# A fused attention and expert kernel: activations transposed in 32x32 blocks by VectorE after a regrouping by DMA, in place of TensorE transposes

**Trace summary.** How to read it: one execution, slowest core, us unless ns; L and a number is a source line. 1 busy time by engine, 2 the same in 40 slices (tenths; PEclk the granted TensorE clock), 3 DMA queues, 4 the chain that set the end, 5 groups by cost and what they waited for, 6 DMA issues and landing times.

```text
span 2136.2 us, 37482 instructions
## 1 busy us (share of the span) xinstructions
PE 2081.8 (97%) x15707; PEld 1684.0 (79%) x15707; DVE 1105.8 (52%) x1664; ACT 670.1 (31%) x1035; POOL 518.4 (24%) x308
## 2 busy tenths in 40 slices
PE   7999999999999999988899999999999999999997
PEld 5877777777777888866688888888888888888886
DVE  6665666666667777667643534344333443334211
ACT  3333323223334343332333232233232322324221
POOL 2333333333332333344011112111121111201111
PEclk9999999999999999999899999999999999999999
DMA  6211223233232101111333233232331423314211
GB/s 207 77 59 62 80 80 106 80 98 122 82 102 81 44 37 41 60 61 60 126 91 86 73 79 89 52 95 59 88 89 45 112 59 70 97 49 100 58 20 20
DMA packets 68485, 165.44 MB, mean 77 GB/s; under 512 B 5648, under 2 KB 6032, under 8 KB 68368
## 3 DMA queue, kind: packets, MB, share of 16 engines
q1 hardware_dynamic: 54032, 130.24, 18.8%
q0 software_dynamic: 14336, 33.56, 8.8%
HBM read 112.40 MB, written 51.38 MB: 77 GB/s over the span
## 4 chain that ended last, share of the span: by engine, by line
PE 51%; DVE 0%; POOL 0%; ACT 0%; issue 0%; POOLq 0%
PE ps_e L57 17%; PE ps_e L58 16%; PE ps_e L59 16%; PE ps_e L1664 1%; PE ps_e L139 1%; POOL out_rows L1568 0%; DVE xgt_lo L1734 0%; ACT x_res L1636 0%; DVE w_lo L1729 0%; ACT w_hi L1604 0%; POOLq L1567 0%
## 5 line engine op out<-in xcount | busy, mean ns | idle before, releaser
L57 PE MATMUL ps_e<-xgt_hi,w_hi 128*128 128x512 f32 x1024 | 404.3, 395 | 2.8 <-DVE xgt_lo L1734 2.8
L59 PE MATMUL ps_e<-xgt_hi,w_lo 128*128 128x512 f32 x1024 | 399.1, 390 | 0.0
L58 PE MATMUL ps_e<-xgt_lo,w_hi 128*128 128x512 f32 x1024 | 398.9, 390 | 0.0
L1754 DVE TENSOR_TENSOR hm<-ps_e,silu 128x512 f32<-128x512 f32 x128 | 88.5, 692 | 531.9 <-PE ps_e L59 531.2
L57 PEld LDWEIGHTS ps_e<-xgt_hi,w_hi 128*128 128x128 f32 x1024 | 192.6, 188 | 41.0 <-DVE xgt_lo L1734 3.0
L59 PEld LDWEIGHTS ps_e<-xgt_hi,w_lo 128*128 128x128 f32 x1024 | 192.5, 188 | 40.7
L168 POOL DMA_INDIRECT x_in<-xn_rows,idx x64 | 75.9, 1186 | 612.1 <-DVE idx L160 303.8
L58 PEld LDWEIGHTS ps_e<-xgt_lo,w_hi 128*128 128x128 f32 x1024 | 192.8, 188 | 37.9
L449 POOL TENSOR_TENSOR pn_sb<-p_sb,s_rec 128x1024 f32<-128x1024 f32 x64 | 122.3, 1911 | 390.0 <-DVE s_rec L1120 389.9
L57 PE MATMUL ps<-xt_hi,wqk_hi 128*128 128x512 f32 x512 | 211.3, 413 | 0.0
L1624 ACT ACTIVATE h_hi<-hm 128x512 fp32r<-128x512 f32 x128 | 81.0, 632 | 392.3 <-DVE hm L1754 389.4
(11 more groups left out here) (176 smaller groups left out, 3602.6 us busy)
## 6 DMA issues: line engine op xcount, KB each, us to landing
xn<-in_w SPq DMA_DIRECT2D x48, 512.0 KB, 3.6
raw<-in_w SPq DMA_DIRECT2D x48, 512.0 KB
x_res<-in_x SPq DMA_DIRECT2D x16, 1024.0 KB, 5.6
out_rows<-x_res SPq DMA_DIRECT2D x16, 1024.0 KB, 4.2
xn_rows<-xn SPq DMA_DIRECT2D x11, 1024.0 KB, 5.1
x_in<-in_x SPq DMA_DIRECT2D x10, 1024.0 KB, 7.7
x_f<-in_x SPq DMA_DIRECT2D x5, 1024.0 KB, 5.3
xn_rows<-x_f SPq DMA_DIRECT2D x5, 1024.0 KB, 10.1
```

Source lines behind the costliest of these rows:

```text
L57: nc.tensor.matmul(out, w_hi, x_hi, start=start, stop=False)
L58: nc.tensor.matmul(out, w_hi, x_lo, start=False, stop=False)
L59: return nc.tensor.matmul(out, w_lo, x_hi, start=False, stop=stop)
L1754: v.tensor_tensor(hm[:, m % 2, :], ps[:, 2 * (m % 2) + 1, :], silu[:, m % 2, :], ALU.mult).then_inc(hm_ready, 1)
```

**Starting point.**

- median of 3 runs: 2139.42 us (2135.58 to 2139.76)
- profiled execution: 2137.95 us, span 2136.2 us
- TensorE matmul (PE) busy: 2081.8 us, 97%
- VectorE (DVE) busy: 1105.8 us, 52%
- ScalarE (ACT) busy: 670.1 us, 31%
- GpSimd (POOL) busy: 518.4 us, 24%
- window 0 to 40 us: PE busy 26.44 us, DMA share 0.73
- window 420 to 540 us: PE busy 118.78 us, DVE 80.77, POOL 40.71, DMA share 0.34
- window 1400 to 2000 us: PE busy 600.00 us, DVE 231.16, DMA share 0.32
- DMA queue q1: 54032 packets, 130.24 MB, 18.8% of 16 engines' span

**Reference program.**

```python
def reference(x, qkv_w, qkv_b, proj_w, proj_b, rel_bias, Wg, W1, W2, W3):
    # x (2, 4096, 512); 16 heads of 32, windows of 64 rows; 8 experts, hidden 1024
    xn = (x - mean(x)) / sqrt(var(x) + 1e-5)

    # attention in windows
    q, k, v = split(xn @ qkv_w + qkv_b)
    attn = softmax(q @ k.T / sqrt(32) + relative_bias)
    a = (attn @ v) @ proj_w + proj_b

    # experts choose rows: capacity 8192 / 8 = 1024 rows each
    rows = xn.reshape(8192, 512)
    top_vals, token_idx = top_k((rows @ Wg.T).T, 1024)
    token_w = softmax(top_vals)
    xg = rows[token_idx]
    y = (silu(xg @ W1.T) * (xg @ W3.T)) @ W2.T * token_w
    f = zeros_like(rows).at[token_idx].add(y)

    return x + a + f
```

**Change tried.** The TensorE transposes of both stages are replaced, except that of the first chunk. A full transpose is made of two moves: 32-row quadrants are regrouped between partitions by DMA, and each 32x32 block is then transposed by VectorE. In the first stage the normalised rows are written with their columns in quadrant order, stored to DRAM, and loaded back by four transfers with packets of 512 bytes (`load_back`); VectorE transposes the blocks into `xt_plain`, ScalarE makes `xt_hi`, and GpSimd (formerly VectorE) makes `xt_lo`. The row tiles and the transposed tiles exist in two alternating sets; `x_f` is a tile of its own in the shared part. The gate of a chunk takes the unsplit float32 values: four matmuls in place of eight, and it moves into the middle of the chunk before. The first chunk keeps TensorE's transpose and stores its rows in quadrant order by 16 transfers with pieces of 128 bytes (`keep_first`). In the second stage 16 transfers inside SBUF regroup the gathered rows from `x_in` to `xn` (`spread`), with packets of 512 bytes, and VectorE transposes in place. The loop over chunks 1 to 4 is written out, and rows are worked ahead by 7 chunks in place of 6. The host program is unchanged.

```diff
-        self.x_in, self.x_res, self.xn = (sb(n, [P, TT, C]) for n in ("x_in", "x_res", "xn"))
-        self.hot_b = self.xn[:, 0:2, :].bitcast(BF16).rearrange("p a (t b) -> p a t b", b=P)
-
-        self.raw = [self.xn[:, 2:4, :].rearrange("p a b -> p (a b)"), sb("raw", [P, 1024])[:, :]]
+        self.rows_at = [nc.sbuf_base, nc.sbuf_base + 4 * TT * C]
+        self.x_in, self.xn, self.x_res, self.x_f = (sb(n, [P, TT, C]) for n in ("x_in", "xn", "x_res", "x_f"))
+        self.hot_b = self.x_f[:, 0:2, :].bitcast(BF16).rearrange("p a (t b) -> p a t b", b=P)
...
+def by_quadrant(row):
+
+    return row.rearrange("p (i k c) -> p k i c", i=NQ, k=KC)
+
+
+def by_tile(row):
+
+    return row.rearrange("p (k i c) -> p k i c", i=NQ, k=KC)
+
+
+def in_blocks(rows):
+
+    return rows.rearrange("p t n -> p (t n)").rearrange("p (b k c) -> p b k c", k=KC, c=QD)
...
+def spread(nc, sp, k):
+
+
+    rows = k.xn[:, :, :].rearrange("p t n -> p (t n)").rearrange("p (t a n) -> p t a n", t=TT, a=NQ)
+    for a in range(NQ):
+        for i in range(NQ):
+            sp.dma_start(rows[QD * i:QD * (i + 1), :, a, :],
+                         k.x_in[QD * a:QD * (a + 1), :, KC * QD * i:KC * QD * (i + 1)]).then_inc(k.xs_in, 16)
+
+
+SPREAD = 16 * NQ * NQ
...
+        rows = (lists.x_in, lists.xn)
+        plain_at = [nc.sbuf_base + 4 * KC * T * i for i in range(2)]
+        xt_plain = [sb(f"xt_plain_{i}", [P, KC, T]) for i in range(2)]
+        xt_hi, xt_lo = ([nc.alloc_sbuf_tensor_at(f"{n}_{i}", [P, KC, T], F32R, offset=at[i]) for i in range(2)]
+                        for n, at in (("xt_hi", lists.rows_at), ("xt_lo", plain_at)))
...
+            def keep_first():
+
+                sp.wait_ge(xn_ready, TT)
+                for t in range(TT):
+                    for i in range(NQ):
+                        sp.dma_start(by_quadrant(d["xn"][0, :, t, :])[:, :, i, :], by_tile(xt_f[:, t, :])[:, :, i, :]).then_inc(xn0_stored, 16)
+
             def keep_xn(c):
 
                 sp.wait_ge(xn_ready, TT * (c + 1))
-                sp.dma_start(d["xn"][c], xn[:, :, :]).then_inc(xn_stored, 16)
+                sp.dma_start(d["xn"][c], xt_plain[c % 2][:, :, :]).then_inc(xn_stored, 16)
+
+            def load_back(c):
+
+                if c < FAR:
+                    sp.wait_ge(xn_stored, 16 * c)
+                else:
+                    sp.wait_ge(xnf_stored, 16 * (c - FAR + 1))
+                    sp.wait_ge(k_mm, G * (c - 1))
+                for i in range(NQ):
+                    sp.dma_start(rows[c % 2][QD * i:QD * (i + 1), :, :].rearrange("p t n -> p (t n)").rearrange("p (b e) -> p b e", e=KC * QD),
+                                 d["xn_quads"][c, i]).then_inc(xn_back, 16)
...
-                sp.dma_start(x_in[:, :, :], d["x"][c]).then_inc(x_loaded, 16)
+                if c >= 2:
+                    sp.wait_ge(k_mm, G * (c - 1))
+                sp.dma_start(rows[c % 2][:, :, :], d["x"][c]).then_inc(x_loaded, 16)
...
+            for c in range(NCH - 1):
+                n, j = c + 1, c + LEAD
+                if c >= 1 and n < FAR:
+                    load_x(n)
+                if FAR < j <= NCH:
+                    load_back_ahead(j - 1)
                 if c == HUNT:
                     load_terms()
-                if c + 1 < FAR:
-                    keep_xn(c + 1)
-                else:
-                    load_xn_back(c + 1)
-                if c + 2 < FAR:
-                    load_x(c + 2)
-                store_out(c - 1)
-                load_res(c)
-                if c + LEAD < NCH:
-                    keep_xn_ahead(c + LEAD)
-                if c + LEAD + 1 < NCH:
-                    sp.wait_ge(xnf_stored, 16 * (c + LEAD - FAR + 1))
-                    load_x_ahead(c + LEAD + 1)
-
-            sp.wait_ge(xt_mm, KC * NCH)
+                if n < FAR:
+                    keep_xn(n)
+                load_back(n)
+                if c == 1:
+                    sp.wait_ge(xn0_stored, 16 * TT * NQ)
+                    load_x_ahead(FAR)
+                if FAR < j < NCH:
+                    load_x_ahead(j)
+                if n < FAR:
+                    keep_scores(n)
+                if FAR < j <= NCH:
+                    keep_scores_ahead(j - 1)
+                if c >= 1:
+                    store_out(c - 1)
+                    load_res(c)
+                if FAR <= j < NCH:
+                    keep_xn_ahead(j)
+
+            sp.wait_ge(lists.list_step, 1)
             for u in range(2):
                 sp.dma_start(lists.raw[u], d["w13"][0, u]).then_inc(lists.w_in[u], 16)
             store_out(NCH - 2)
             load_res(NCH - 1)
+            sp.wait_ge(lists.xg_in, 16 * TT)
+            sp.wait_ge(k_mm, G * NCH)
+            spread(nc, sp, lists)
             store_out(NCH - 1)
...
+            def xt_lo_part(c):
+                if c < FAR:
+                    pool.wait_ge(gate_mm, c + 1)
+                for k in range(KC):
+                    pool.wait_ge(xt_hi_ready, KC * c + k + 1)
+                    nc.gpsimd.tensor_tensor(xt_lo[c % 2][:, k, :], xt_plain[c % 2][:, k, :], xt_hi[c % 2][:, k, :].bitcast(F32),
+                                            ALU.subtract).then_inc(xt_ready, 1)
...
             def xt_hi_part(c):
+                act.wait_ge(turned, KC * c)
                 for k in range(KC):
-                    act.wait_ge(xt_mm, KC * c + k + 1)
-                    nc.scalar.activation(xt_hi[:, k, :], ps[:, X_BANK[k], :], ACT.Copy).then_inc(xt_hi_ready, 1)
+                    nc.scalar.activation(xt_hi[c % 2][:, k, :], xt_plain[c % 2][:, k, :], ACT.Copy).then_inc(xt_hi_ready, 1)
...
-            def xt(c):
-
-                if isinstance(c, int) and c >= FAR:
-                    pe.wait_ge(xn_back, 16 * (c - FAR + 1))
-                else:
-                    pe.wait_ge(xn_ready, TT * (c + 1))
+            def first_xt():
+
+                pe.wait_ge(xn_ready, TT)
                 for k in range(KC):
-
-                    if not isinstance(c, int) or c >= 1:
-                        if k == 0:
-                            pe.wait_ge(o_ready, G * (c - 1) + 1)
-                        elif k == 1 and (not isinstance(c, int) or c >= 2):
-                            pe.wait_ge(out_ready, TT * (c - 1))
-                        elif k == 2:
-                            pe.wait_ge(q_ready, G * c)
-                        elif k == 3:
-                            pe.wait_ge(k_ready, G * c)
                     for t in range(TT):
-                        i = nc.tensor.transpose(ps[:, X_BANK[k], P * t:P * (t + 1)], xn[:, t, P * k:P * (k + 1)], ident[:, :])
+                        i = nc.tensor.transpose(ps[:, X_BANK[k], P * t:P * (t + 1)], xt_f[:, t, P * k:P * (k + 1)], ident[:, :])
                     i.then_inc(xt_mm, 1)
 
-            def gate(c):
-
-
-                pe.wait_ge(xt_ready, KC * (c + 1))
+            def first_gate():
+
+
+                pe.wait_ge(xt_ready, KC)
                 for k in range(0, KC, 2):
                     for j in range(4):
-                        x_part = (xt_hi, xt_lo)[j % 2][:, k + j // 2, :].bitcast(F32)
-                        i = nc.tensor.matmul(ps[32 * j:32 * (j + 1), G_BANK, :], wg[:, k + j // 2, :], x_part,
+                        x_part = (xt_hi, xt_lo)[j % 2][0][:, k + j // 2, :].bitcast(F32)
+                        i = nc.tensor.matmul(ps[32 * j:32 * (j + 1), G0_BANK, :], wg[:, k + j // 2, :], x_part,
                                              start=(k == 0), stop=(k == KC - 2))
                 i.then_inc(gate_mm, 1)
 
-            def xt_ahead(j, k):
-                if k == 0:
-                    pe.wait_ge(xnf_ready, TT * (j - FAR + 1))
-                    pe.wait_ge(out_ready, TT * (j - LEAD))
-                elif k == 1:
-                    pe.wait_ge(s_ready, G * (j - LEAD) + 3)
-                elif k == 3:
-                    pe.wait_ge(xtf_ready, KC * (j - FAR) + 1)
-                for t in range(TT):
-                    i = nc.tensor.transpose(ps[:, F_BANK[k], P * t:P * (t + 1)], x_f[:, t, P * k:P * (k + 1)], ident[:, :])
-                i.then_inc(xtf_mm, 1)
+            def gate(c):
+
+
+                pe.wait_ge(turned, KC * c)
+                if c >= 2:
+                    pe.wait_ge(out_ready, TT * (c - 2) + 2)
+                for k in range(KC):
+                    i = nc.tensor.matmul(ps[32 * k:32 * (k + 1), G_BANK, :], wg[:, k, :], xt_plain[c % 2][:, k, :], start=True, stop=True)
+                i.then_inc(gate_mm, 1)
 
             def gate_ahead(j):
-                pe.wait_ge(xtf_ready, KC * (j - FAR + 1))
-                pe.wait_ge(s_ready, G * (j - LEAD + 1))
+                pe.wait_ge(turned_f, KC * (j - FAR + 1))
+                pe.wait_ge(out_ready, TT * (j - LEAD) + 3)
                 for k in range(KC):
                     i = nc.tensor.matmul(ps[32 * k:32 * (k + 1), GF_BANK, :], wg[:, k, :], xt_f[:, k, :], start=True, stop=True)
                 i.then_inc(gatef_mm, 1)
...
```

(199 more changed lines are left out.)

158 lines of the change are left out of this document (67 added, 91 removed).

**Outcome.** Faster: a run takes 2.8% less time than it did.

The changed kernel takes 2080.66 us (median of 4 runs, 2073.18 to 2082.87) against 2139.31 us of the kernel before (4 runs, 2135.58 to 2139.76). The ratio is 0.9723, with a 95% interval of 0.9697 to 0.9750: 58.65 us less. The profiled execution took 2073.18 us, with a span of 2071.4 us.

A forecast was written before the change was run, and what follows sets the result against it. The prediction took TensorE, busy for 97% of the span, to set the time. From 2139 us it took 77 us of removed TensorE work and added 18 us of allowances: 2080 us, between 2063 and 2110.

The forecast's parts named there:

- The second stage, 29 us: Second stage: 15 blocks of 16 transposes leave TensorE, 29 us saved; the sixteenth, at the stage's start, goes to VectorE.
- The first stage, 48 us of work: First stage: 20 transpose blocks leave TensorE, 39 us, and half the gate's matmuls in 10 chunks, 9 us.
- Loss at the start, 10 us: First chunks: 8192 pieces of 128 bytes delay chunk 1's store and reload, for which its gate waits; 10 us allowed.
- Loss in the other chunks, 5 us of short waits at the gate: Chunks after the first ones: TensorE waits briefly at the gate; 5 us allowed in all.
- The change of stage, 3 us: Boundary between first and second stage: 3 us added to the time.
- VectorE's transposes, estimated at 0.7 to 1.2 us: VectorE gains four block transposes per chunk and half, 0.7 to 1.2 us each; it was expected to have room.
- The allowances of 18 us: Whole kernel: 18 us set against the saving, for the stage boundary (3), first chunks (10) and other gate waits (5).
- The way to slower: Store, reload, VectorE and GpSimd miss each chunk's middle by 5 us or more: 2157 us; slower had chance 0.05.

**Why the prediction was right, and where its steps were not.**

**The main cause.** The kernel is 58.65 us faster because 35 blocks of 16 transposes (priced at 1.95 us each) and half of ten gates (0.9 us each) left the program of TensorE, which sets the pace. The prediction said so. With 15 blocks of unused transposes put back in the second stage alone, the changed kernel took 2107.27 in place of the 2079.06 us that it takes in a second measurement, and one expert took 137.09 us, as before the change, in place of 133.12 us. With 15 blocks put back in the first stage alone it took 2099.90 us. Together that is 28.2 + 20.8 = 49.0 us of the 58.65 us that were won. The five blocks of rows worked ahead and the gate were not put back on their own; the stretches that hold them are the ones with more than one block's gain (2.7 us in each of chunks 1 to 4, 5.8 us in each of chunks 5 to 9).

**The second stage, 29 us: right.** The prediction took 15 blocks of 1.95 us; the stage became 29.1 us shorter, and 30.0 us longer again with the blocks put back. VectorE's 64 transposes of 0.70 us and the transfers by which the rows are regrouped cost nothing there: TensorE waits for neither after the stage's start.

**The first stage, 48 us of work: right as work, and given back in part.** A chunk is counted here from its first scores to those of the next. Chunks 1 to 4 gained 10.7 us where 11.4 were summed up; a block put back in chunks 1 to 3 cost 1.73 and not 1.95 us, as long as nothing waited. Chunks 5 to 9 gained 28.9 us where their blocks and gates give 24.0. The kernel before also had 3.0 us of waits ahead of the transposes of the rows worked ahead, by the profile; the other 1.9 us are not explained. Chunk 10 gained 4.2 us where one block gives 1.95: TensorE's wait in it fell from 1.7 to 1.0 us, and with the longer wait a stretch of 3.4 us at a granted clock of 0.50 is gone, which had cost about 1.6 us (an estimate: its products start 0.43 us apart, and 0.23 us at a granted clock of 1.00).

**Loss at the start, 10 us: right in size, wrong in its main cause.** The prediction blamed 8192 pieces of 128 bytes queued ahead of the store and reload of chunk 1, and priced them at 30 us of all 16 DMA engines. In the trace the 8192 packets of 128 bytes took 13 ns each, 6.7 us of all 16. Chunk 0 fell short of its sum by 6.3 + 2.85 = 9.1 us. With the rows stored whole TensorE still waited 7.0 us at the gate (7.3 to 10.2 us with the pieces). The pieces lengthened the way of chunk 1's rows by 0.9 to 3.0 us, from 11.3 to between 12.2 and 14.3 us. Most of the loss is this way itself, by DRAM and back, now inside chunk 0, together with the order of VectorE: behind the third line below it waits 5.3 us for the rows, which left by the first and were fetched by the second, and its later work and TensorE's gate start late. The lines are of the changed kernel's timeline:

```profile
38.91 0.39 SPq L357 DMA_DIRECT2D xn_rows<-xt_plain  x1
44.38 2.10 SPq L367 DMA_DIRECT2D xn<-xn_rows  x4
...
51.12 1.30 DVE L1133 STREAM_TRANSPOSE xt_plain<-xn 128x512 f32<-128x512 f32 x2 [5.30 <-DMA xn<-xn_rows]
...
55.03 1.94 PE L771 MATMUL ps<-xt_plain,wg 128*32 128x512 f32 x8 [7.91 <-DVE xt_plain L1133]
```

The way of the rows from the issue of the store to the first block transpose is 51.12 - 38.91 = 12.2 us. Moving the gate 3.9 us of work later on TensorE won 1.6 us at most (chunk 0 took 49.9 us, against 48.4 to 51.5 us in the profiles with the gate at its place), since VectorE waited there for 7.5 us all the same. TensorE's wait also cost it the clock: in the stretch from 51.7 to 58.5 us, most of it in and just behind the wait of 7.9 us, the granted clock was 0.50 of full speed, which is 1.2 GHz (columns: window, length, busy time and instructions of each engine, granted clock, DMA share, GB/s):

```profile
51.70:58.50 6.80, 3.47 (x12) 1.52 (x13) 5.32 (x9) 2.19 (x4) 3.33 (x3) 0.50 0.01 2
```

**Loss in the other chunks, 5 us of short waits at the gate: the step that missed.** No gate but that of chunk 0 waited. In chunks 11 to 14 the change gained nothing, they became 2.1 us longer, where 7.8 us of TensorE's work had gone: 9.9 us lost. The main cause is that `xt_lo` moved from VectorE to GpSimd and was put ahead of GpSimd's subtraction for the third score group. Its four operations take 5.05 us, the exponential waits for the subtraction, ScalarE's copy of K stands behind the exponential, and the fourth scores wait for that copy. With `xt_lo` behind the subtraction in these chunks and chunk 10 the kernel took 2071.49 in place of 2079.06 us, and the waits of 1.0 to 2.3 us were gone. Chunks 11 to 14 took 229.3 in place of 237.3 us, so that 8.0 of the 9.9 us had this cause. Part of the 8.0 us is the clock: behind chunk 14's wait of 2.3 us the granted clock was 0.51 for 3.4 us, and without the wait it stayed at 1.00. Of the other 1.9 us, some 0.9 us are the 0.22 us by which a block is worth less than its price in each of the four chunks, if the 1.73 us measured in chunks 1 to 3 hold here; the rest is not explained. The prediction had weighed VectorE's added work and had not asked what GpSimd's would stand in front of. On GpSimd one `xt_lo` takes 1291 ns; on VectorE it took 683 ns before, and 1291 / 683 is 1.89. The Trainium skill, GPSIMD Engine Reference, section "Elementwise — side-by-side cycle accounting", gives a ratio of 1.96 for an addition of two tensors; the trace nearly agrees.

**The change of stage, 3 us: right.** The last chunk and the boundary became 1.7 us longer. Four block transposes of VectorE (2.49 us) now stand ahead of the first split, in the chain:

```profile
989.55 2.49 DVE xn L1784 x4
992.04 1.10 DVE w_lo L1778
993.15 2.45 DVE xgt_lo L1789 x4
```

**VectorE's transposes, estimated at 0.7 to 1.2 us: right at the lower end**, 0.68 to 0.70 us. The Trainium skill, VectorE: DVE Perf Modes, section "The three transpose paths", says that VectorE transposes blocks of 32x32 each for itself and never a whole 128x128 tile; that is why the change needs the regrouping by DMA. Queue q1 carries 32.5 MB more for it (162.77 against 130.24 MB).

**The sum.** The allowances of 18 us met losses of 9.1 + 9.9 + 1.7 = 20.7 us. Only the last had wholly the cause that the prediction gave; the first had it in part, and the second was not asked for. The surplus of chunks 5 to 10 (4.9 + 2.25 us) and of the time ahead of chunk 0 (2.1 us) more than made up for the excess of 2.7 us. All these stretches are of one execution of 2073.18 us, which won 64.8 us by its span; the median won 58.65 us, and where the median's execution spent the difference is known only in part (chunk 13's clock and chunk 5's wait in a second profile). That the forecast of 2080 us stands beside a median of 2080.66 us is thus partly luck. The way to slower, in which every middle of a chunk misses its rows, did not come: in the whole run the block transposes waited for a reload once.

**What to carry to other kernels.**

On a kernel whose TensorE is busy for 97%, work taken from its program is worth nearly its full length on the chain (1.95 us per block of 16 transposes here, 29.1 us in the second stage), if the data's detour over DMA and another engine is started a good part of a loop ahead. Check the engines that inherit the work one by one, in their own order: ask for each what stands behind the new operations and who waits for that, since here 5 us of new work per chunk on an engine busy for 29% of the span cost 7.6 us over five chunks, until it was moved behind one operation of 1.9 us. Look at the granted clock behind each wait too: a wait of 2.3 us in one chunk here was followed by 3.4 us at half clock. And look at the first pass of a software pipeline apart, because it has no earlier pass in which the detour could hide: an in-order wait there (5.3 us on VectorE) holds up the engines that need VectorE's later work too, at either place of the gate that was tried.

**What the runs showed of the hardware.**

- Two executions of the same program differed by 5.1 us in span (2071.4 and 2076.5 us), by up to 1.6 us in single chunks and not at all in most. In chunk 13 the 1.5 us are the clock: behind the same wait of 1.7 us the granted clock was 1.00 in one execution and 0.50 for 3.4 us in the other. The 1.2 us in chunk 5 stay open.
- The 8192 packets of 128 bytes of chunk 0's store took 13 ns each. The store of chunk 1 behind them took 5.5 to 7.8 us from its issue to the reload, and 4.2 us with the rows stored whole.
- A block of 16 transposes of 128x128 float32 cost TensorE 1.95 us in the second stage and 1.73 us when put back in chunks 1 to 3.
- A transpose of 128x512 float32 in blocks of 32x32 took VectorE 0.68 to 0.70 us.
